# Interaction-network kernel: sixteen tiles of x from DRAM for layer 1, one arrangement of h1, three tiles split on VectorE

## The chip, the cores and the metric
The kernel runs on one core of a Trainium2 chip. The metric is the device time of one execution in microseconds, as the median of several runs. Engines are named PE (TensorE), ACT (ScalarE), DVE (VectorE), POOL (GpSimd) and SP (SyncE, which only issues DMAs here). Each runs its own instruction stream in order and waits on semaphores.

## The reference
A compressed interaction network over x of 512 samples, 32 fields, D = 32. Three layers, each of this form, with h = x in the first:

```python
for i, (W, b) in enumerate(zip(Ws, bs)):
    O = W.shape[0]; H = h.shape[1]
    z = jnp.einsum('bhd,bmd,ohm->bod', h, x, W.reshape(O, H, F))
    z = jax.nn.relu(z + b[None, :, None])
    if i < n_layers - 1:
        half = O // 2
        h, direct = (z[:, :half, :], z[:, half:, :])
    else:
        direct = z
    directs.append(direct)
return jnp.sum(jnp.concatenate(directs, axis=1), axis=-1)
```

Layers 0 and 1 have 128 outputs, 64 of which go on as h and 64 are summed over D ("direct"); layer 2 has one output. All data are float32.

## The kernel before
The 512 x 32 columns (sample, d) are cut into 32 chunks of 512; `i` is the chunk. For each chunk products of rows of h and rows of x are formed elementwise (128 rows by 512 columns make a tile) and contracted with the weights on PE, the sum over tiles in one PSUM bank.

**Granules.** A granule is four tiles, (i, j). Granule (i, 0) is layer 0 of chunk i+1: x times rotated copies of x, where the symmetry of x_h x_m lets four tiles and a small "stack" (made once for two chunks, from `x_pair`) do. Granules (i, 1) to (i, 4) are layer 1 of chunk i: 64 rows of h1 times 32 fields, 2048 products, 16 tiles. Before, h1 lies in PSUM in two arrangements and each is multiplied with eight tiles of x: four near tiles (`xn`, which serve layer 0 too) and four far tiles (`xf`). The near load of a chunk has a fifth tile, the plain fields, which ACT copies to the PSUM tile `shared` (`copy_fields`) as the other factor of layer 0.

**Splitting.** A plain float32 tile costs PE much more than a tile in the reduced form float32r. So most tiles are split in two such parts, hi and lo, and contracted in three matmuls: w_hi x hi (L288), w_lo x hi (L289), w_hi x lo (L300). ACT makes hi (L573), POOL makes lo = prod - hi (L563). `SPLIT = (3, 2, 3, 2, 3)` is how many tiles of each granule go this way. In granules 1 and 3 of chunks from 1 on DVE splits one further tile: it writes the product into the PSUM tile `prod_d` (`multiply_d`, L408), ACT copies it to hi_d (L578), DVE subtracts (`make_lo_d`, L414), and PE uses L293, L294, L296. Tiles that are left go unsplit (L283, two records each in the trace).

**Order.** All orders are written out by hand in each engine's block. DVE may write the products of (i, j) when PE has done (i-1, j) (`granule_done`). ACT's list for a chunk also holds the exits of PSUM: `leave_hidden0` makes h1 of the next chunk out of acc0 (two instructions of 64 rows, L602, for the first arrangement, four of 32 rows, L607, for the second), `leave_direct0` (L613), and `leave1` for layer 1 (L623, L629). PE may write acc0 again only when h1 and direct0 of the chunk that is in it have left. SP has one in-order list of loads; a load that reuses a place waits for the DVE instructions that read it. `xn` has three places, `xf` two. Layer 2 (`layer2`, L337) runs on PE in even chunks after granule 3, on h2 of two chunks, and DVE takes its result in odd chunks (`use_u`).

**Opening.** Chunks 0 and 1 have their layer 0 in `opening`, tile by tile as loads arrive; PE does small idle products (`IDLE_PRODUCTS`) while it waits.

## Time and profile before

| | us |
|---|---|
| median of 3 runs | 518.87 (518.22 to 518.98) |
| profiled execution, time | 518.28 |
| profiled execution, span of its instructions | 516.5 |
| PE busy | 507.9 |
| POOL busy | 480.6 |
| ACT busy | 457.4 |
| DVE busy | 454.6 |
| bytes moved | 86.18 MB, mean 167 GB/s |

The span runs from the first to the last instruction. Starts in a timeline are exact; ends of PE instructions are modelled, so the step from one start to the next is the better measure of what one costs. Small gaps between engines' busy shares and 100% may be waits on others or nothing at all; the chain of waits tells which engine the end of the kernel hangs on at each time.

### The profile page before, as it was taken

To read this page: it belongs to the slowest core of one execution; us is meant where nothing else is said; L and a number is where in the kernel's file an instruction comes from. 1 tells how busy PE (TensorE), PEld (TensorE's weight loads), DVE (VectorE), ACT (ScalarE), POOL (GpSimd) and SP (SyncE) were. 2 spreads that over 40 slices of the span, in tenths; PEclk is the share of its full clock that TensorE was granted. 3 is DMA by queue.
4 is the path that set the end of the run, shared out by engine and by line. 5 is a ranking of instruction groups with operands and counts; after the bars stand their busy time and mean duration, and the time that the engine had idled before them with its cause. 6 is when DMAs were issued, how large, how long until landed. Compare 5 with 4: busy or idle time off the path is not lost.

```text
span 516.5 us, 5766 instructions
## 1 busy us (share of the span) xinstructions
PE 507.9 (98%) x1959; PEld 357.8 (69%) x1959; DVE 454.6 (88%) x379; ACT 457.4 (89%) x574; POOL 480.6 (93%) x167
## 2 busy tenths in 40 slices
PE   8999999999999999999999999999999999999996
PEld 5456776777777777777777777777777777677774
DVE  4999898989989899898989989899898989989782
ACT  1899999999999999999899998989989898998871
POOL 1599999999999999999999999999999999999982
PEclk9999999999999999999999999999999999999999
DMA  8955464343645424464443546424364442542000
GB/s 293 380 198 204 184 225 180 118 153 140 225 183 213 152 109 168 175 225 183 163 147 111 212 183 225 173 111 145 162 225 183 187 151 99 195 183 91 1 0 20
DMA packets 15436, 86.18 MB, mean 167 GB/s; under 512 B 2416, under 2 KB 4720, under 8 KB 7472
## 3 DMA queue, kind: packets, MB, share of 16 engines
q1 hardware_dynamic: 15408, 85.83, 45.2%
q8 instruction: 15, 0.25, 0.2%
q14 instruction: 13, 0.11, 0.1%
HBM read 85.56 MB, written 0.26 MB: 166 GB/s over the span
## 4 chain that ended last, share of the span: by engine, by line
PE 89%; DVE 3%; DMA 2%; issue 2%; ACT 1%; SPq 1%; DVEq 0%; ACTq 0%
PE acc L283 25%; PE acc L289 18%; PE acc L288 17%; PE acc L300 17%; PE acc L294 3%; PE acc L293 3%; PE acc L296 3%; PE u L337 3%; DVE prod L400 3%; DMA xf<-in_x_far 2%; PE acc L366 1%; ACT h L607 1%; SPq L219 0%; ACT hi L573 0%; SPq L223 0%
## 5 line engine op out<-in xcount | busy, mean ns | idle before, releaser
L563 POOL TENSOR_TENSOR lo<-prod,hi 128x1536 fp32r<-128x1536 f32 (+2 forms) x158 | 474.3, 3041 | 11.2 <-ACT hi L573 10.4
L288 PE MATMUL acc<-hi,w_hi 128*128 128x512 f32 x407 | 223.1, 548 | 0.0
L573 ACT ACTIVATE hi<-prod 128x1536 fp32r<-128x1536 f32 (+2 forms) x158 | 202.7, 1298 | 12.5 <-DVE prod L400 11.6
L289 PE MATMUL acc<-hi,w_lo 128*128 128x512 f32 x407 | 160.6, 394 | 0.0
L400 DVE TENSOR_TENSOR prod<-xf,h 128x2048 f32<-128x2048 f32 x64 | 146.1, 2283 | 1.6 <-ACT h L607 1.1
L283 PE MATMUL acc<-prod,w1s 128*128 128x512 f32 x266 | 135.8, 596 | 0.4 <-issue 0.4
L400 DVE TENSOR_TENSOR prod<-xn,h 128x1536 f32<-128x1536 f32 (+1 forms) x64 | 113.0, 1766 | 18.9 <-ACT h L607 16.7
L300 PE MATMUL acc<-lo,w_hi 128*128 128x512 f32 x407 | 120.0, 394 | 0.7 <-POOL lo L563 0.7
L288 PEld LDWEIGHTS acc<-hi,w_hi 128*128 128x128 f32 x407 | 76.7, 188 | 48.5 <-issue 33.8
L289 PEld LDWEIGHTS acc<-hi,w_lo 128*128 128x128 f32 x407 | 76.7, 188 | 48.4 <-issue 37.6
L300 PEld LDWEIGHTS acc<-lo,w_hi 128*128 128x128 f32 x407 | 76.7, 189 | 19.8 <-POOL lo L563 1.1
L607 ACT ACTIVATE h<-acc,b0s 32x512 f32<-32x512 f32 x124 | 79.9, 644 | 3.1
L400 DVE TENSOR_TENSOR prod<-xn,shared 128x2048 f32<-128x2048 f32 x30 | 68.3, 2278 | 0.0
L414 DVE TENSOR_TENSOR lo_d<-prod_d,hi_d 128x512 fp32r<-128x512 f32 x62 | 42.6, 687 | 21.1 <-ACT hi_d L578 21.1
L283 PEld LDWEIGHTS acc<-prod,w1s 128*128 128x128 f32 x266 | 48.9, 189 | 13.8 <-issue 4.4
L602 ACT ACTIVATE h<-acc,b0s 64x512 f32<-64x512 f32 x62 | 40.1, 647 | 16.3 <-PE acc L366 13.1
L408 DVE TENSOR_TENSOR prod_d<-xn,h 128x512 f32<-128x512 f32 x62 | 42.7, 689 | 0.0
L578 ACT ACTIVATE hi_d<-prod_d 128x512 fp32r<-128x512 f32 x62 | 36.8, 593 | 1.1
L283 PE MATMUL acc<-prod,w0s 128*128 128x512 f32 x60 | 30.7, 594 | 1.0 <-ACT h L607 1.0
L623 ACT ACTIVATE h<-acc,b1s 64x512 f32<-64x512 f32 (+1 forms) x33 | 21.8, 663 | 5.9 <-PE acc L300 5.6
L294 PE MATMUL acc<-hi_d,w_lo 128*128 128x512 f32 x62 | 25.0, 403 | 0.0
L293 PE MATMUL acc<-hi_d,w_hi 128*128 128x512 f32 x62 | 24.5, 396 | 0.0
(55 smaller groups left out, 311.4 us busy)
## 6 DMA issues: line engine op xcount, KB each, us to landing
xn<-in_x_near SPq DMA_DIRECT2D x30, 1280.0 KB, 5.4
xf<-in_x_far SPq DMA_DIRECT2D x32, 1024.0 KB, 6.6
xp<-in_x_pair SPq DMA_DIRECT2D x15, 384.0 KB, 7.6
xt<-in_x_cols SPq DMA_DIRECT2D x16, 128.0 KB, 7.5
xn<-in_x_near SPq DMA_DIRECT2D x3, 512.0 KB, 5.9
w1s<-in_w SPq DMA_DIRECT2D x2, 512.0 KB, 9.4
xn<-in_x_near SPq DMA_DIRECT2D x1, 768.0 KB, 9.2
w0s<-in_w SPq DMA_DIRECT2D x1, 384.0 KB, 6.9
```

The source lines that it names most:

```text
L283: mm = pe.matmul(acc[:, :], w[t], prod[:, place, t, :], start=closes[0] and t == parts, stop=closes[1] and not parts and t == GROUP - 1)
L288: pe.matmul(acc[:, :], w_hi[t], hi[:, place, t, :], start=False, stop=False)
L289: pe.matmul(acc[:, :], w_lo[t], hi[:, place, t, :], start=False, stop=False)
L294: pe.matmul(acc[:, :], w_lo[whole], hi_d[:, at, :], start=False, stop=False)
L300: mm = pe.matmul(acc[:, :], w_hi[t], lo[:, place, t, :], start=False, stop=closes[1] and t == parts - 1)
L400: dve.tensor_tensor(prod[:, n % RING, 0:whole, :], fields[:, 0:whole, :], by.unsqueeze(1).broadcast_to([P, whole, CHUNK]), ALU.mult).then_ ...
L408: dve.tensor_tensor(prod_d[:, :], fields[:, GROUP - 1, :], by, ALU.mult).then_inc(prod_d_ready, 1)
L414: dve.tensor_tensor(lo_d[:, dve_place(j), :], prod_d[:, :], hi_d[:, dve_place(j), :].bitcast(F32), ALU.subtract).then_inc(lo_d_ready, 1)
L563: pool.tensor_tensor(lo[:, place, some, :], prod[:, place, some, :], hi[:, place, some, :].bitcast(F32), ALU.subtract).then_inc(lo_ready, 1)
L573: act.activation(hi[:, n % RING, some, :], prod[:, n % RING, some, :], ACT.Copy).then_inc(hi_ready, 1)
L602: act.activation(h1[half * HALF:(half + 1) * HALF, 0, :], acc[0:HALF, :], ACT.Relu, bias=b0s[0:HALF, :]).then_inc(h1_ready, 1)
L607: act.activation(h1[q * FIELDS:(q + 1) * FIELDS, 1, :], acc[of, :], ACT.Relu, bias=b0s[of, :]).then_inc(h1_ready, 1)
```

## The change
- Layer 1 takes one arrangement of h1 and sixteen tiles of x: four near tiles, used for layer 0 too, and twelve others (`xo`, from the new input `x_other`, one place for each of the granules 2 to 4). The far tiles, the second arrangement and its four L607 instructions a chunk are gone. The two places of `h1` now hold two chunks. Near tiles have two places instead of three.
- DVE splits a tile in granules 1, 2 and 3 instead of 1 and 3. `SPLIT` stays.
- hi and lo have a buffer for each granule; ACT makes hi_d in a function of its own, `make_hi_d`; the orders on DVE and ACT are rewritten; `leave1(i)` moves from chunk i+1 to the head of chunk i+2.
- Opening: near tiles of chunk 0 and the weights of layer 0 come in fewer, larger loads; the biases, w2 and pick_b ride with the weights of layer 0.

The core of the diff:

```diff
-ROT = 8
+ROT = 16
-T1 = 2 * ROT
+T1 = ROT
-XN_RING = 3
-XF_RING = 2
+XN_RING = 2
-DVE_GRANULES = (1, 3)
+DVE_GRANULES = (1, 2, 3)
-IDLE_PRODUCTS = ((10, 2, 4, 0), (0, 3, 0, 0))
+IDLE_PRODUCTS = ((13, 0, 2, 0), (0, 2, 0, 0))
...
-        xf = sb("xf", [P, XF_RING, GROUP, CHUNK])
+        xo = sb("xo", [P, GRANULES - 2, GROUP, CHUNK])
...
-            load_near_part(0, 0, NEAR + 1, opening_loaded[0])
-            load_w0(0, slice(0, 1))
-            load_near_part(0, NEAR + 1, NEAR + 2, opening_loaded[1])
-            load_w0(1, slice(1, 3))
+            load_near_part(0, 0, NEAR + 2, opening_loaded[0])
+            load_w0(0, 0, 2 * P * 2)
+            load_w0(1, 2 * P * 2, 2 * P * T0 + SMALL)
             load_near_part(0, NEAR + 2, NEAR_TILES, xn_loaded[0])
-            load_w0(2, slice(3, T0))
...
             for i in range(chunks):
                 if i + XN_RING <= last:
-                    sp.wait_ge(prod_ready, number(i, 3) + 1)
-                    if i:
-                        sp.wait_ge(prod_d_ready, dve_number(i, 3))
+                    sp.wait_ge(prod_ready, number(i, 1) + 1)
+                    if dve_split(i, 1):
+                        sp.wait_ge(prod_d_ready, dve_number(i, 1))
                     load_near(i + XN_RING)
-                if i + XF_RING <= last:
-                    sp.wait_ge(prod_ready, number(i, 4) + 1)
-                    load_far(i + XF_RING)
+                for j in range(2, GRANULES):
+                    if i < last:
+                        sp.wait_ge(prod_ready, number(i, j) + 1)
+                        if dve_split(i, j):
+                            sp.wait_ge(prod_d_ready, dve_number(i, j))
+                        load_other(i + 1, j)
...
-                    pe.wait_ge(h1_ready, 6 * left)
+                    pe.wait_ge(h1_ready, 2 * left)
                     pe.wait_ge(direct0_ready, left)
...
+            def make_hi_d(i, j):
+                if not dve_split(i, j):
+                    return
+                act.wait_ge(prod_d_ready, dve_number(i, j))
+                if i > 1:
+                    act.wait_ge(granule_done, number(i - 1, j) + 1)
+                act.activation(hi_d[:, dve_place(j), :], prod_d[:, :], ACT.Copy).then_inc(hi_d_ready, 1)
...
-            def leave_hidden0(i, which):
+            def leave_hidden0(i):
                 act.wait_ge(granule_done, number(i - 1, 0) + 1)
                 acc = u if i == 1 else acc0
-                if i:
-                    act.wait_ge(prod_ready, number(i - 1, 4 if which else 2) + 1)
+                if i > 1:
+                    act.wait_ge(prod_ready, number(i - 2, 4) + 1)
+                if i > 2:
+                    act.wait_ge(prod_d_ready, dve_number(i - 2, DVE_GRANULES[-1]))
+                for half in range(2):
+                    act.activation(h1[half * HALF:(half + 1) * HALF, i % 2, :], acc[0:HALF, :], ACT.Relu,
+                                   bias=b0s[0:HALF, :]).then_inc(h1_ready, 1)
```

ACT, chunk 2 (an even chunk), from its hi of granule 0 on. Before:

```order
L573 ACTIVATE hi<-prod 128x1536
L573 ACTIVATE hi<-prod 128x1024
L578 ACTIVATE hi_d<-prod_d 128x512
L607 ACTIVATE h<-acc,b0s 32x512 x4
L644 ACTIVATE shared<-xn 128x512
L573 ACTIVATE hi<-prod 128x1536
L623 ACTIVATE h<-acc,b1s 64x512
L629 ACTIVATE direct<-acc,b1s 64x512
L573 ACTIVATE hi<-prod 128x1024
L578 ACTIVATE hi_d<-prod_d 128x512
L573 ACTIVATE hi<-prod 128x1536
L602 ACTIVATE h<-acc,b0s 64x512 x2
```

The same chunk on ACT after the change, from its hi of granule 0 on (L587 is hi, L595 hi_d, L655 `copy_fields`, L620 h1):

```order
L587 ACTIVATE hi<-prod 128x1536
L587 ACTIVATE hi<-prod 128x1024
L595 ACTIVATE hi_d<-prod_d 128x512
L587 ACTIVATE hi<-prod 128x1536
L595 ACTIVATE hi_d<-prod_d 128x512
L655 ACTIVATE shared<-xn 128x512
L587 ACTIVATE hi<-prod 128x1024
L595 ACTIVATE hi_d<-prod_d 128x512
L620 ACTIVATE h<-acc,w_small 64x512 x2
L587 ACTIVATE hi<-prod 128x1536
```

The copy of the fields now stands behind hi_d of granule 2, and h1 of the next chunk ahead of hi of granule 4 in even chunks as well.

DVE, chunk 2, from the layer-0 product on. Before:

```order
L400 TENSOR_TENSOR prod<-xn,shared 128x2048
L400 TENSOR_TENSOR prod<-xn,h 128x1536
L408 TENSOR_TENSOR prod_d<-xn,h 128x512
L400 TENSOR_TENSOR prod<-xf,h 128x2048
L414 TENSOR_TENSOR lo_d<-prod_d,hi_d 128x512
L400 TENSOR_TENSOR prod<-xn,h 128x1536
L408 TENSOR_TENSOR prod_d<-xn,h 128x512
L400 TENSOR_TENSOR prod<-xf,h 128x2048
L414 TENSOR_TENSOR lo_d<-prod_d,hi_d 128x512
```

The same chunk on DVE after the change (L405 products, L413 prod_d, L419 lo_d):

```order
L405 TENSOR_TENSOR prod<-xn,shared 128x2048
L405 TENSOR_TENSOR prod<-xn,h 128x1536
L413 TENSOR_TENSOR prod_d<-xn,h 128x512
L405 TENSOR_TENSOR prod<-xo,h 128x1536
L419 TENSOR_TENSOR lo_d<-prod_d,hi_d 128x512
L413 TENSOR_TENSOR prod_d<-xo,h 128x512
L405 TENSOR_TENSOR prod<-xo,h 128x1536
L419 TENSOR_TENSOR lo_d<-prod_d,hi_d 128x512
L413 TENSOR_TENSOR prod_d<-xo,h 128x512
L405 TENSOR_TENSOR prod<-xo,h 128x2048
L419 TENSOR_TENSOR lo_d<-prod_d,hi_d 128x512
```

Each lo_d stands behind the product of the next granule.

SP in the opening, from the first load of w1 to the first loads that wait for products. Before:

```order
L216 DMA w1s<-in_w 128x1024 x2
L207 DMA xf<-in_x_far 128x2048
L244 DMA b1s<-in_b 128x1
L245 DMA w2s<-in_w 128x64
L246 DMA b2s<-in_b 128x1
L203 DMA xn<-in_x_near 128x2560
L207 DMA xf<-in_x_far 128x2048
L227 DMA xp<-in_x_pair 96x1024
L212 DMA xt<-in_x_cols 128x256 x2
L253 DMA idents<-in_ident 128x128
L254 DMA pick_bs<-in_pick_b 128x4
```

SP in the opening after the change:

```order
L226 DMA w1s<-in_w 128x1024
L217 DMA xo<-in_x_other 128x2048
L226 DMA w1s<-in_w 128x1024
L217 DMA xo<-in_x_other 128x2048 x2
L236 DMA xp<-in_x_pair 96x1024
L222 DMA xt<-in_x_cols 128x256 x2
L256 DMA idents<-in_ident 128x128
L212 DMA xn<-in_x_near 128x2560
L217 DMA xo<-in_x_other 128x2048 x3
```

The near tiles of chunk 2 (L203, now L212) move from ahead of the second far load to behind all loads that need no wait.

## Rows read from the trace of the kernel before
**Rows 1.** The page: busy time, share of the span and instructions by engine.
```profile
PE 507.9 (98%) x1959; PEld 357.8 (69%) x1959; DVE 454.6 (88%) x379; ACT 457.4 (89%) x574; POOL 480.6 (93%) x167
```
**Rows 2.** Windows: stretch, its length, busy us by engine, granted clock, DMA share, GB/s.
```profile
200.00:300.00 100.00, 100.00 (x389) 71.34 (x389) 91.18 (x74) 93.62 (x119) 98.55 (x33) 1.00 0.45 161
```
**Rows 3.** The chain that ended last: start us, us, what.
```profile
207.28 0.86 PE acc L283 x2
...
209.06 0.23 PE acc L293
...
209.53 0.23 PE acc L296
...
216.96 0.91 PE acc L283 x2
...
247.80 0.91 PE acc L283 x2
```
**Rows 4.** Groups by form: busy us, mean ns of one, idle before.
```profile
L563 POOL TENSOR_TENSOR lo<-prod,hi 128x1536 fp32r<-128x1536 f32 x92 | 321.2, 3508 | 8.8 <-ACT hi L573 8.0
L563 POOL TENSOR_TENSOR lo<-prod,hi 128x1024 fp32r<-128x1024 f32 x65 | 156.4, 2408 | 1.6 <-ACT hi L573 1.6
L573 ACT ACTIVATE hi<-prod 128x1536 fp32r<-128x1536 f32 x92 | 136.1, 1481 | 8.4 <-DVE prod L400 8.0
L607 ACT ACTIVATE h<-acc,b0s 32x512 f32<-32x512 f32 x124 | 79.9, 644 | 3.1
L573 ACT ACTIVATE hi<-prod 128x1024 fp32r<-128x1024 f32 x65 | 68.2, 1049 | 4.0 <-DVE prod L400 3.6
L414 DVE TENSOR_TENSOR lo_d<-prod_d,hi_d 128x512 fp32r<-128x512 f32 x62 | 42.6, 687 | 21.1 <-ACT hi_d L578 21.1
L578 ACT ACTIVATE hi_d<-prod_d 128x512 fp32r<-128x512 f32 x62 | 36.8, 593 | 1.1
L613 ACT ACTIVATE direct<-acc,b0s 64x512 f32<-64x512 f32 x31 | 21.3, 687 | 0.8
```
**Rows 5.** Waits of the whole trace: us in total, times, longest.
```profile
DVE lo_d L414 <- ACT hi_d L578: 21.1, 30, 1.0
DVE prod L400 <- ACT h L607: 17.8, 16, 1.2
...
PE acc L300 <- POOL lo L563: 0.7, 1, 0.7
```
**Rows 6.** Timeline of DVE in the opening: start us, us, instruction.
```profile
25.49 2.28 DVE L400 TENSOR_TENSOR prod<-xn,shared 128x2048 f32<-128x2048 f32 x1
27.69 1.75 DVE L400 TENSOR_TENSOR prod<-xn,h 128x1536 f32<-128x1536 f32 x1
29.36 0.69 DVE L408 TENSOR_TENSOR prod_d<-xn,h 128x512 f32<-128x512 f32 x1
29.95 0.69 DVE L446 TENSOR_TENSOR shared<-shared,xp 96x512 f32<-96x512 f32 x1
```
**Rows 7.** Timeline of PE: granule 0 of chunks 2 and 3.
```profile
49.63 1.13 PE L283 MATMUL acc<-prod,w0s 128*128 128x512 f32 x2 [1.03 <-ACT h L607]
...
65.61 1.02 PE L283 MATMUL acc<-prod,w0s 128*128 128x512 f32 x2
```
**Rows 8.** Windows of the opening; the last figure is GB/s.
```profile
4.00:6.00 2.00, 1.72 (x9) 1.45 (x8) 0.89 (x2) 0.00 (x0) 0.00 (x0) 1.00 0.93 318
...
20.00:22.00 2.00, 2.00 (x7) 1.00 (x6) 2.00 (x2) 1.10 (x2) 0.72 (x1) 1.00 1.00 421
...
24.00:26.00 2.00, 1.68 (x7) 0.94 (x5) 2.00 (x2) 1.95 (x4) 2.00 (x3) 1.00 1.14 243
```
**Rows 9.** Chain: first far load; then landing of near loads, 60 to 480 us.
```profile
7.05 11.75 DMA xf<-in_x_far
...
DMA to landing us min/median/max: 5.3/5.4/6.9
```
**Rows 10.** Windows: the end of the span.
```profile
514.00:516.50 2.50, 0.00 (x0) 0.00 (x0) 0.00 (x0) 0.00 (x0) 0.00 (x0) 0.79 0.27 106
```

More of the change, by code:

```diff
@@ L19 @@
 BLOCKS = PAIR // P
-ROT = 8
+ROT = 16
+NEAR_FIRST = 4
+SHIFT = 8
 GROUP = 4
 T0 = GROUP + 2
-T1 = 2 * ROT
+T1 = ROT
 X4, NEAR = 0, 1
@@ L99, in sem @@
             return ctx.enter_context(nc.semaphore(name))
-        w0s = sb("w0s", [P, T0, 2, P])
+        w0_small = sb("w0_small", [P, 2 * P * T0 + SMALL])
+        w0s = w0_small[:, 0:2 * P * T0].rearrange("p (t k o) -> p t k o", k=2, o=P)
         w0a = w0s[:, :, 0, :]
+        small = w0_small[:, 2 * P * T0:]
+        b0s, b1s, b2s = (small[:, k:k + 1] for k in range(3))
+        w2s = small[:, 3:3 + 2 * FIELDS]
+        pick_bs = small[:, 3 + 2 * FIELDS:]
         w1s = sb("w1s", [P, T1, P])
@@ L195, in near_loads, with place, before @@
             return 16 * (i // XN_RING + 1)
-        def far_loads(i):
-            return 16 * (i // XF_RING + 1)
+        def place(j):
+            return (1 + j) % RING
+        def before(i, j):
+            return number(i - 1, j) if i else (0 if j == GRANULES - 1 else None)
         @block.sync
@@ L279, in contract @@
                 n, parts, parts_d = number(i, j), split(i, j), dve_split(i, j)
-                place, whole = n % RING, GROUP - parts_d
+                whole = GROUP - parts_d
                 pe.wait_ge(prod_ready, n + 1)
                 for t in range(parts, whole):
-                    mm = pe.matmul(acc[:, :], w[t], prod[:, place, t, :], start=closes[0] and t == parts,
+                    mm = pe.matmul(acc[:, :], w[t], prod[:, place(j), t, :], start=closes[0] and t == parts,
                                    stop=closes[1] and not parts and t == GROUP - 1)
@@ L719 @@
     lane, quadrant = np.arange(P) % fields, np.arange(P) // fields
-    rotated = [(lane + 4 * t + quadrant) % fields for t in range(ROT)]
-    near = np.stack([lane] + rotated[:GROUP], axis=1)
-    far = np.stack(rotated[GROUP:], axis=1)
+    tiles = [(lane + 2 * t + quadrant // 2) % fields for t in range(ROT)]
+    other = (lane + SHIFT * (quadrant % 2)) % fields
+    near = np.stack([other] + tiles[NEAR_FIRST:NEAR_FIRST + GROUP], axis=1)
     x_near = np.ascontiguousarray(chunked[:, near]).reshape(-1, NEAR_TILES * CHUNK)
-    x_far = np.ascontiguousarray(chunked[:, far]).reshape(-1, GROUP * CHUNK)
+    alone = np.stack([np.stack(tiles[first:first + GROUP], axis=1) for first in LAYER1[1:]])
+    x_other = np.ascontiguousarray(chunked[:, alone]).reshape(-1, GROUP * CHUNK)
     half = fields // 2
@@ L733 @@
     mirrored = np.zeros((P, T0, P), w0.dtype)
-    for s in range(16):
-        m = np.arange(fields)
-        rows = s % 4 * fields + m
-        straight[rows, s // 4] = w0[:, m, (m + s) % fields].T
-        if s:
-            mirrored[rows, s // 4] = w0[:, (m + s) % fields, m].T
+    for t in range(GROUP):
+        for row in range(P):
+            a, b = other[row], tiles[NEAR_FIRST + t][row]
+            straight[row, t] = w0[:, a, b]
+            if a != b:
+                mirrored[row, t] = w0[:, b, a]
     m = np.arange(half)
@@ L748 @@
     w1 = np.zeros((P, T1, P), w1_all.dtype)
-    for j, (which, far_tiles) in enumerate(LAYER1):
+    for j, first in enumerate(LAYER1):
         for t in range(GROUP):
-            h = lane + fields * ((quadrant + which) % 2)
-            w1[:, j * GROUP + t] = w1_all[:, h, rotated[far_tiles * GROUP + t]].T
+            w1[:, j * GROUP + t] = w1_all[:, lane + fields * (quadrant % 2), tiles[first + t]].T
     w2 = np.zeros((2, HALF, 2, fields), np.asarray(L0_rec_W2).dtype)
```

205 lines of the change are left out of this document (95 added, 110 removed).

## Prediction
> **What bounds the kernel now.** I read the page first: TensorE is busy 98% of the span, GpSimd 93%, ScalarE 89%, VectorE 88% [rows 1]. Four engines near their limit mean that averages decide nothing, so next came the busy time of a steady stretch, 200 to 300 us: PE 100.00 of 100, POOL 98.55, ACT 93.62, DVE 91.18 [rows 2]. Then the chain that ended last: from about 50 us it is PE alone, and the same instruction of the pattern recurs at 216.96 and 247.80, 30.84 us for a pair of chunks [rows 3]. So the steady part is PE work end to end, with POOL 1.5% behind. Two things can change the time: how long PE works in a pair, and when PE gets into that dense state.
>
> The opening is different. There the chain runs over DVE products, and PE waits for others: the last such wait ends at 49.63 (1.03 us, for the ACT instruction L607), and chunk 3 starts on PE at 65.61 [rows 7].
>
> **Part 1: one more tile split.** A tile that isn't split costs PE two records, 0.86 us in the chain; one split by DVE costs three records from L293 to L296 of 0.23 to 0.24, 0.70 us together [rows 3]. Granule 2 of chunks 1 to 31 has one tile fewer of the first kind and one more of the second: 0.16 us a chunk, 0.32 a pair, so PE's pair falls from 30.84 to 30.52. Over all 31 chunks that is 5.0 us, if PE stays dense.
>
> **Part 2: do the other engines keep up with 30.52?**
> POOL's splits don't change: six of three tiles and four of two a pair, 6 x 3.51 + 4 x 2.41 = 30.7, less an overlap of some 0.05 at each of ten starts, 30.2; from its busy share it is 0.9855 x 30.84 = 30.4 at most [rows 2, 4]. It fits, with 0.1 to 0.3 to spare.
> ACT loses eight L607 a pair (8 x 0.644 = 5.2 us) and gains two hi_d copies (1.2) [rows 4]: from 28.9 (93.6%) to about 24.9. It has room for waits, about 5 us a pair.
> DVE is the engine that pays. Back to back, a product of four tiles starts 2.20 before the next instruction (25.49 to 27.69), one of three 1.67, one into prod_d 0.60 [rows 6]; a lo_d takes 0.69, since the next instruction mostly waits for it [rows 4]. Before, these make 6 x 2.20 + 4 x 1.67 + 4 x 0.60 + 4 x 0.69 = 25.1; the busy share gives 0.9118 x 30.84 = 28.1 [rows 2], which leaves 3.0 for the stack product, its remainder, v and the sums, and I take 3.4 with the hops between them. After: 4 x 2.20 + 6 x 1.67 + 6 x 0.60 + 6 x 0.69 + 3.4 = 29.9 of 30.52, that is 16.6 for an odd chunk and 13.3 for an even one. DVE fits only if its waits go. It waited 21.1 us for hi_d and 17.8 us for L607 [rows 5]. The second wait goes with L607. The first shrinks, because each lo_d now stands behind a 1.67 us product after its prod_d, while ACT needs 1.05 or 1.48 for hi and then 0.59 for hi_d [rows 4].
>
> The new wait is on ACT. With two places for the near tiles in place of three, SP issues near tiles of chunk i+2 only after the prod_d of granule 1 in chunk i, and copy_fields wants them in the same chunk, ahead of hi of granule 3. The load takes 5.3 to 6.9 us, median 5.4 [rows 9]. In an even chunk ACT gets there 3.7 us after the issue (product 1.67, hi 1.48, hi_d 0.59), so it waits 1.7 us. Queued behind it on ACT are hi and hi_d of granule 3, h1 of the next chunk and hi of granule 4. DVE asks for that hi_d only after lo_d, prod_d and the product of granule 4, 8.1 us after the issue; ACT has it at 5.4 + 0.6 + 1.05 + 0.59 = 7.6. Cover 0.5 us, and 0.6 more from DVE's spare time in a pair: the wait costs nothing while the load takes up to 6.5 us. In odd chunks the stack work puts ACT 5.6 us behind the issue, and it hardly waits. PE is 7 us and more behind DVE, so neither shows there.
>
> DMA: a pair of chunks moves 9.4 MB instead of 5.2. At 421 GB/s, a rate of the opening [rows 8], that is 22.4 us of 30.5. It fits, and a load for the next chunk has about 13 us to land.
>
> **Part 3: the opening.** b0 comes inside a weight load and the first products start some 0.7 us earlier, but this earlier start isn't what later steps wait for. Those are the bytes. Before, near tiles of chunk 2 had a place of their own and lay ahead of DVE's need; its layer-0 product started at 25.49 [rows 6]. Now they go out behind sixteen other loads, since their place is free only after the product of granule 1 of chunk 0: 9.80 MB with them included. The first far tile was the end of 5.64 MB and landed at 7.05 + 11.75 = 18.80 [rows 9]. The other 4.16 MB: 3.83 at 421 GB/s is 9.1 us, and 0.33 in small rows at the 243 GB/s of 24 to 26 us is 1.35 [rows 8]. That gives 29.2; the larger first loads may win back up to 1 us of a stretch that ran at 318 GB/s [rows 8]. I take 28.9. copy_fields adds 0.6 and hops 0.1: DVE starts (1,0) at 29.6, four us later than before. From there DVE is the chain: chunk 1 without v 15.8, chunk 2 13.3, so (3,0) at 58.7. PE may start (3,0) only when direct0 of chunk 3 is out, which ACT writes after the stack: 6.8 to the end of the stack product, 0.6 and 0.7 on ACT, at 66.9 (0.59 for the copy, 0.69 for L613) [rows 4]. PE by its own work would be free at 65.9, as its wait at 49.63 goes with L607. Against 65.61 before: 1.3 us lost. A later or earlier landing shifts this one for one.
>
> By the Trainium skill, "DMA: Bandwidth & Descriptors", section "Bandwidth", loads from HBM are bound near 358 GB/s for a core. By that figure the 4.16 MB would take some 11.6 us or more and the opening would lose about 1.5 us further. The trace is against it: 421 GB/s over a window, and the measurement decides [rows 8].
>
> **The sum.** From (3,0) on, 29 chunks at 0.16: -4.7. Opening: +1.3 (it contains chunks 1 and 2). The tail keeps its instructions. The profiled execution took 518.28 for a span of 516.5: 518.28 + 1.3 - 4.7 = 514.9. It lies 0.6 below the median of the three runs, 518.87, so I forecast 515.5.
>
> **Rivals.**
> A, DVE becomes the bound and it gets slower. If the near load in even chunks takes 7.2 us instead of 5.4 (its row has 6.9 as the most, and traffic grows by four fifths), DVE waits 1.3 a pair and its pair is 31.2. That is 0.36 above PE's old one, 14.5 pairs: +5.2 +1.3, about 525. It decides from 6.5 us, where DVE's pair reaches PE's new one. At 6.9 the pair is 30.9, and 518.87 + 1.3 + 14.5 x 0.06 = 521. For it: DVE at 98%. Against: by bytes the queue is empty when SP issues.
> B, POOL becomes the bound. If it goes on losing about 0.4 a pair waiting for hi, as the trace has it between 98.55 and 100, its pair is 30.6 to 30.8: half the gain or all of it goes, 516.5 to 520. Against: those waits came behind L607, and PE waited for POOL once in the whole trace, 0.7 us [rows 5]: it had a lead, so a pause in POOL needn't reach PE.
> C, the opening costs more: near tiles land at 31, or PE's clock drops in a wait of some 2 us at (1,0), as it reads 0.79 in the idle last stretch [rows 10]. Loss 3 to 4: 517 to 518.5.
> D, the opening costs nothing, as the bytes come 1.3 us sooner: 514.
> E, loads are held down by the memory side. At the 318 GB/s of 4 to 6 us all along [rows 8] the 3.83 MB take 12.0 us instead of 9.1: 518.4, and a pair's 9.4 MB take 29.6 of 30.5, just inside. The rule cited above is of this kind; by its figure the time would lie between this and the forecast.
>
> **Chances.** Forecast, 514.2 to 516.8: 0.50. A 0.16, B 0.12, C 0.11, D 0.08, E 0.03. A difference under about 0.2% (1.0 us) can't be told from no change by a measurement of this kernel. Faster takes the forecast, D, half of C and half of B: 0.70. Same takes the other halves and E, 0.14; slower is A, 0.16. The range 513.2 to 521.0 holds all but the larger part of A, with 1 us below D for an opening that gains more.
>
> **What would show it.** Right: a pair period on PE of 30.5; no L607; PE's last wait before about 67 us on direct0 (L626), (3,0) starting at 66 to 68; ACT waiting in even chunks for in_x_near, 1.5 to 2 us; DVE 96 to 98% busy in 200 to 300, POOL 99%; near landing 5.3 to 6.4. Wrong: PE waits in the steady part, naming prod or hi_d (A) or lo (B); layer 0 of chunk 2 on DVE well before 28 or after 31 (D, C); a granted clock under 1.00 before 60 us.

## The result, and the profile after

| | before | after |
|---|---|---|
| median, us | 518.67 (4 runs, 518.22 to 518.98) | 512.27 (4 runs, 511.61 to 512.49) |
| profiled execution, us | 518.28 | 512.46 |
| its span | 516.5 | 510.7 |

The ratio of the times is 0.9875, with a 95% interval of 0.9858 to 0.9892. The kernel is faster, as forecast, but by 6.4 us and not by the forecast's 3.4; 512.27 lies below the low end of the range, 513.2. Two slow executions among the runs below, of 721 and 1039 us, are left out of the medians and ratios. In the rows of after, L288 is an unsplit tile, L293/L294 the matmuls on hi, L305 those on lo, L298/L299/L301 a tile split by DVE, L342 layer 2.

The page after (busy us, share of the span, instructions), for [rows 1]:

```profile
PE 499.7 (98%) x1986; PEld 361.5 (71%) x1986; DVE 477.2 (93%) x440; ACT 396.1 (78%) x477; POOL 480.3 (94%) x167
```

The steady window of after, for [rows 2] (stretch, length, busy PE, PEld, DVE, ACT, POOL, clock, DMA share, GB/s):

```profile
200.00:300.00 100.00, 100.00 (x402) 73.37 (x401) 98.37 (x91) 81.90 (x100) 100.00 (x34) 1.00 0.87 314
```

DVE went from 91.18 to 98.37, ACT from 93.62 to 81.90, POOL from 98.55 to 100.00, and PE is still busy all the time. So the change in the steady part must be read from what PE does in a pair of chunks. The chain that ended last, of after, for [rows 3] (start us, us, what; first an all-split granule 2 of an odd chunk, then granule 3, then the instruction that recurs):

```profile
206.37 0.86 PE acc L288 x2
207.24 0.23 PE acc L293
...
209.29 0.23 PE acc L293
...
212.01 0.86 PE acc L288 x2
...
215.79 0.91 PE acc L288 x2
...
246.10 0.91 PE acc L288 x2
```

The pair is 246.10 - 215.79 = 30.31 us, where it was 30.84. Granule 2 takes 212.01 - 209.29 = 2.72 us for twelve matmuls, 0.227 each. The prediction reckoned with 0.233 (0.70 for three).

Waits of after, for [rows 5] (us in total, times, longest):

```profile
ACT shared L655 <- DMA xn<-in_x_near: 32.0, 17, 2.9
```

Groups of after by form, for [rows 4] (busy us, mean ns | idle before):

```profile
L577 POOL TENSOR_TENSOR lo<-prod,hi 128x1536 fp32r<-128x1536 f32 x92 | 323.9, 3546 | 4.2 <-ACT hi L587 3.9
L577 POOL TENSOR_TENSOR lo<-prod,hi 128x1024 fp32r<-128x1024 f32 x65 | 158.6, 2442 | 1.8 <-ACT hi L587 1.8
L419 DVE TENSOR_TENSOR lo_d<-prod_d,hi_d 128x512 fp32r<-128x512 f32 x93 | 63.6, 684 | 1.1 <-ACT hi_d L595 1.0
```

DVE's wait for hi_d fell from 21.1 us in 62 instructions to 1.0 in 93, because each lo_d now stands behind another product. POOL lost 8.8 us waiting ahead of its three-tile splits and now loses 4.2. ACT waits for near tiles instead, 32.0 us, and PE hardly shows it: between (3,0) and 500 us its only gap over 0.1 us is one of 0.12.

The opening of after, for [rows 6, 7]. DVE, ACT and PE timelines (start us, us, instruction [idle before, releaser]):

```profile
29.09 2.29 DVE L405 TENSOR_TENSOR prod<-xn,shared 128x2048 f32<-128x2048 f32 x1 [3.76 <-ACT shared L655]
```

```profile
55.11 0.60 ACT L655 ACTIVATE shared<-xn 128x512 f32<-128x512 f32 x1 [1.87 <-DMA xn<-in_x_near]
...
65.22 0.59 ACT L608 ACTIVATE stack<-shared 96x512 fp32r<-96x512 f32 x1 [0.25 <-DVE shared L449]
65.83 0.69 ACT L626 ACTIVATE direct<-acc,w_small 64x512 f32<-64x512 f32 x1
```

```profile
66.62 1.10 PE L288 MATMUL acc<-prod,w_small 128*128 128x512 f32 x2 [0.53 <-issue]
...
502.90 0.86 PE L305 MATMUL acc<-lo,w_hi 128*128 128x512 f32 x3
...
506.83 0.51 PE L397 MATMUL shared<-w_small,v 128*128 128x4 f32 x2 [0.72 <-DVE v L556]
```

DVE waits 3.76 us for the near tiles of chunk 2 and starts at 29.09. Chunk 3 starts on PE at 66.62, as soon as direct0 (L626) is out at 66.52; before it was 65.61.

Windows of after, for [rows 8] (same columns as above), and the landing of near loads between 60 and 480 us, for [rows 9]:

```profile
4.00:6.00 2.00, 2.00 (x14) 1.98 (x13) 0.82 (x2) 0.00 (x0) 0.00 (x0) 1.00 1.01 407
20.00:22.00 2.00, 2.00 (x8) 1.15 (x7) 1.72 (x1) 1.18 (x2) 1.43 (x1) 1.00 0.99 410
24.00:26.00 2.00, 2.00 (x9) 1.30 (x8) 1.33 (x1) 1.61 (x3) 2.00 (x3) 1.00 1.15 433
```

```profile
DMA to landing us min/median/max: 5.3/5.5/6.1
```

**Where the 5.8 us of the spans lie.** Take three stretches on PE: up to (3,0), from there to the start of the last lo matmuls, and the rest. Before: 65.61, 443.51 (509.12 - 65.61), 7.38. After: 66.62, 436.28 (502.90 - 66.62), 7.80. So the opening lost 1.01, the 29 chunks gained 7.23 (0.249 a chunk), and the end lost 0.42, all of it behind the last matmul (510.7 - 506.83 = 3.87 against 3.43), where only the output's copy and store are left. The end is no firm loss: in the experiments below, whose ends are the same as that of after, it takes from 7.3 to 7.6 us. The gain a chunk is half as large again as the 0.16 of the prediction. Most pairs of after take 30.31, a few early ones up to 30.59; with 30.31 throughout it would be 0.265 a chunk.

### The profile page after: what moved, and what is told of

The parts are those of the page before. It is cut to its first block, busy times and chain, and to the rows that moved or that the text cites. A ratio compares the mean times of both kernels' runs of the same rounds, so it can differ in the third digit from the quotient of the medians.

```text
span 510.7 us, 6050 instructions
## 1 busy us (share of the span) xinstructions
PE 499.7 (98%) x1986; PEld 361.5 (71%) x1986; DVE 477.2 (93%) x440; ACT 396.1 (78%) x477; POOL 480.3 (94%) x167
## 4 chain that ended last, share of the span: by engine, by line
PE 89%; DVE 4%; DMA 4%; issue 1%; ACT 1%; POOL 1%; SPq 0%; DVEq 0%
PE acc L288 20%; PE acc L305 17%; PE acc L293 17%; PE acc L294 17%; PE acc L299 4%; PE acc L298 4%; PE acc L301 4%; PE u L342 3%; DVE prod L405 3%; DMA xo<-in_x_other 2%; DMA xn<-in_x_near 1%; PE acc L371 1%; POOL lo L577 1%; PE acc L331 0%; ACT hi L587 0%
## 5 line engine op out<-in xcount | busy, mean ns | idle before, releaser
L587 ACT ACTIVATE hi<-prod 128x1536 fp32r<-128x1536 f32 (+2 forms) x158 | 205.8, 1303 | 38.2 <-DVE prod L405 37.3
L293 PE MATMUL acc<-hi,w_hi 128*128 128x512 f32 x407 | 211.1, 519 | 0.3 <-ACT hi L587 0.3
L405 DVE TENSOR_TENSOR prod<-xo,h 128x1536 f32<-128x1536 f32 (+1 forms) x96 | 186.1, 1938 | 2.7 <-DMA xo<-in_x_other 1.4
L294 PE MATMUL acc<-hi,w_lo 128*128 128x512 f32 x407 | 159.7, 392 | 0.0
L305 PE MATMUL acc<-lo,w_hi 128*128 128x512 f32 x407 | 119.4, 393 | 2.3 <-POOL lo L577 2.3
L293 PEld LDWEIGHTS acc<-hi,w_hi 128*128 128x128 f32 x407 | 76.4, 188 | 43.9 <-issue 26.7
L294 PEld LDWEIGHTS acc<-hi,w_lo 128*128 128x128 f32 x407 | 76.6, 188 | 42.1 <-issue 30.3
L288 PE MATMUL acc<-prod,w1s 128*128 128x512 f32 x204 | 104.2, 596 | 0.0
L305 PEld LDWEIGHTS acc<-lo,w_hi 128*128 128x128 f32 x407 | 76.1, 188 | 20.7 <-POOL lo L577 3.9
L405 DVE TENSOR_TENSOR prod<-xn,shared 128x2048 f32<-128x2048 f32 x30 | 68.3, 2278 | 3.8 <-ACT shared L655 3.8
L419 DVE TENSOR_TENSOR lo_d<-prod_d,hi_d 128x512 fp32r<-128x512 f32 x93 | 63.6, 684 | 1.1 <-ACT hi_d L595 1.0
L595 ACT ACTIVATE hi_d<-prod_d 128x512 fp32r<-128x512 f32 x93 | 55.3, 595 | 5.1 <-DVE prod_d L413 3.8
L405 DVE TENSOR_TENSOR prod<-xn,h 128x1536 f32<-128x1536 f32 (+1 forms) x32 | 56.5, 1764 | 1.4 <-PE acc L305 1.1
L413 DVE TENSOR_TENSOR prod_d<-xo,h 128x512 f32<-128x512 f32 x62 | 43.2, 696 | 5.7 <-DVE lo_d L419 0.5
L620 ACT ACTIVATE h<-acc,w_small 64x512 f32<-64x512 f32 x62 | 40.0, 645 | 8.0 <-PE acc L333 4.8
L288 PEld LDWEIGHTS acc<-prod,w1s 128*128 128x128 f32 x204 | 37.3, 189 | 9.9 <-issue 3.2
L655 ACT ACTIVATE shared<-xn 128x512 f32<-128x512 f32 x30 | 18.0, 601 | 33.1 <-DMA xn<-in_x_near 32.0
L299 PE MATMUL acc<-hi_d,w_lo 128*128 128x512 f32 x93 | 36.4, 392 | 0.0
L298 PE MATMUL acc<-hi_d,w_hi 128*128 128x512 f32 x93 | 36.3, 390 | 0.0
L301 PE MATMUL acc<-lo_d,w_hi 128*128 128x512 f32 x93 | 36.2, 389 | 0.0
L288 PE MATMUL acc<-prod,w_small 128*128 128x512 f32 x60 | 30.8, 594 | 0.6 <-issue 0.5
```

Of the source, the lines that this page charges most:

```text
L288: mm = pe.matmul(acc[:, :], w[t], prod[:, place(j), t, :], start=closes[0] and t == parts, stop=closes[1] and not parts and t == GROUP - 1)
L293: pe.matmul(acc[:, :], w_hi[t], hi[j][:, t, :], start=False, stop=False)
L294: pe.matmul(acc[:, :], w_lo[t], hi[j][:, t, :], start=False, stop=False)
L298: pe.matmul(acc[:, :], w_hi[whole], hi_d[:, at, :], start=False, stop=False)
L299: pe.matmul(acc[:, :], w_lo[whole], hi_d[:, at, :], start=False, stop=False)
L301: pe.matmul(acc[:, :], w_hi[whole], lo_d[:, at, :], start=False, stop=False)
```

## The experiments

Ratios are against the kernel before, with 95% intervals. "Pair" is the recurrence on PE, as above.

### One tile back: is the whole gain in granule 2?

```diff
-DVE_GRANULES = (1, 2, 3)
+DVE_GRANULES = (1, 3)
```

> The changed kernel with DVE splitting a tile in granules 1 and 3 only, so that granule 2 has its unsplit tile back; everything else stays. Theory P (the price in the prediction, 0.16 us a chunk): PE's pair of chunks goes from 30.31 to 30.63 and the time from 512.3 to 516.9. Theory N (an unsplit tile also slows the matmuls of its granule, 0.25 us a chunk): pair 30.80 to 30.84, time 519.0 to 520.0. Under N the opening's loss of 1.1 us stays, so the time comes out above the kernel before.

```profile
208.22 0.86 PE acc L288 x2
...
211.14 0.86 PE acc L288 x2
```

518.98 us, ratio 1.0002 (0.9990 to 1.0015), pair 30.76. The result is that of theory N and not of P. So without the third DVE split the rest of the change (sixteen tiles, new loads, one arrangement, new orders) gives nothing in the time, and the replaced tile is worth (30.76 - 30.31) / 2 = 0.22 a chunk or a little more. The pair of 30.76 is itself 0.08 under the 30.84 of before; so 0.04 a chunk come with the rest of the change. Part of it is in granule 1, shown here: from 208.22 + 0.86 to 211.14 nine float32r matmuls step at 0.229, although granule 2 has its unsplit tile again.

### The unsplit tile of granule 3: last, and left out

In the first kernel it stands behind the lo matmuls of its granule:

```diff
+                unsplit_last = j == 3 and 0 < i
-                for t in range(parts, whole):
+                for t in range(parts, whole if not unsplit_last else parts):
...
+                if unsplit_last:
+                    for t in range(parts, whole):
+                        mm = pe.matmul(acc[:, :], w[t], prod[:, place(j), t, :], start=False, stop=False)
```

In the second it is left out for chunks from 1 on, so the sum lacks one tile; all other work stays:

```diff
-                for t in range(parts, whole):
+                for t in range(parts, parts if j == 3 and i else whole):
```

> The changed kernel with the unsplit tile of granule 3 contracted last in its granule instead of first, so that it stands next to the unsplit tile of granule 4. If the extra cost of an unsplit tile comes from each change between the two forms of matmul, one change fewer in a chunk saves up to 0.05 us, 1.5 us in all (510.8). If it comes from having such a tile at all, or from the granule's other matmuls, the time stays at 512.3 within 0.3.

```profile
207.79 0.23 PE acc L294
...
209.88 0.23 PE acc L294
...
212.60 0.23 PE acc L294
...
214.64 0.86 PE acc L310 x2
```

511.77 us, ratio 0.9867 (0.9851 to 0.9884): 0.5 us below after, pair about 30.25. The ranges of the two kernels overlap (511.69 to 512.04 and 511.61 to 512.49), so the time alone is weak evidence; the pair is steady. There are now 30 steps in a row without an unsplit tile, and they are not all short: the nine of granule 1 take 2.09 us, 0.232 each, the 21 of granules 2 and 3 take 4.76, 0.227 each.

> The changed kernel without the unsplit tile of granule 3 in chunks from 1 on: this part of layer 1 is left out, so PE has 0.86 to 0.91 us less work a chunk. It asks what is the next bound. POOL was 100% busy between 200 and 400 us with a pair of 30.29 us: if POOL is the next bound, the pair stays at 30.2 to 30.3, PE waits for lo, and the time is 511.0 to 512.3. If POOL and DVE could follow, the pair would fall to 28.5 and the time to 486. In granules 2 and 3, without an unsplit tile, matmuls should step by 0.227 us (theory N: they do so in any granule that has none), against 0.231 to 0.232 if the step has nothing to do with it.

511.35 us, ratio 0.9856 (0.9836 to 0.9876). PE's work fell by 0.9 us a chunk and the time by 0.9 us in all. The steady window and PE's wait in that kernel:

```profile
200.00:300.00 100.00, 96.36 (x391) 70.42 (x390) 98.35 (x90) 81.91 (x99) 100.00 (x34) 1.00 0.85 312
```

```profile
PEld acc L305 <- POOL lo L577: 13.1, 32, 2.3
```

The 13.1 us are waits of weight loads; the matmuls themselves wait for lo 3.9 us in all. PE's idle time is nearly all in one gap a pair, ahead of granule 0 of odd chunks, and it ends when direct0 leaves on ACT, as in the opening:

```profile
248.37 0.68 ACT L626 ACTIVATE direct<-acc,w_small 64x512 f32<-64x512 f32 x1
```

```profile
249.15 0.67 PE L288 MATMUL acc<-prod,w_small 128*128 128x512 f32 x1 [1.13 <-issue]
```

What bounds the kernel is read from the chain that ended last, which in this stretch is POOL alone:

```profile
198.06 63.92 POOL lo L577 x21
```

Its ten splits of a pair take 30.22 to 30.25 us from start to start where nothing disturbs them. So POOL is the next bound, at a pair of 30.25, and DVE at 98.35 is next to it: rival B's engine was within some hundredths of a microsecond of deciding. The pair of 30.25 with the unsplit tile last stands at this bound too, so it may hide a part of what that order saves on PE. The granule without an unsplit tile prices both kinds of tile in this kernel: from its start to that of the next granule 2.04 us pass, in place of 2.95 (0.91 for the unsplit tile), and against the 2.72 of granule 2 a DVE-split tile costs 0.68, so one in place of the other is worth 0.23.

### Does DMA traffic cost anything?

The x_other tiles are loaded for chunks 0 and 1 only; later chunks multiply the old ones, so their products are not the reference's:

```diff
-                        load_other(i + 1, j)
+                        if i == 0:
+                            load_other(1, j)
...
-                    dve.wait_ge(xo_loaded[j - 2], 16 * (i + 1))
+                    dve.wait_ge(xo_loaded[j - 2], 16 * (min(i, 1) + 1))
```

> The changed kernel with the tiles of granules 2 to 4 loaded for chunks 0 and 1 only; later chunks read the old tiles, so most of the input of layer 1 is left out, and 3.1 MB a chunk with it. If the tripled traffic costs nothing in the steady part (prediction), the pair stays at 30.3 us and the time at 512.3 within 0.4. If the traffic slows POOL, DVE or the near load, POOL's 3.51 us and PE's pair fall, and the time by 1 us or more. The near load should land in 5.3 to 5.5 us all the same.

```profile
200.00:300.00 100.00, 100.00 (x402) 73.45 (x401) 98.35 (x91) 82.24 (x100) 100.00 (x34) 1.00 0.31 108
```

512.05 us, ratio 0.9878 (0.9862 to 0.9895). 108 GB/s or 314 GB/s: no engine differs by more than 0.4 points, the pair stays 30.31. Traffic costs nothing that shows (0.2 us in the time, inside the spread of the runs), and it is no cause of the short steps.

### The near load: sooner in the opening, later in the steady part

SP issues the near tiles of chunk 2 ahead of the second pair load, and columns and ident go behind the loads of chunk 1:

```diff
-            sp.wait_ge(stack_prod_ready, 1)
-            load_pair(1, slice(0, STACKED))
-            load_xt(0)
-            load_xt(1)
-            sp.dma_start(idents[:, :], ident).then_inc(final_loaded, 16)
             for i in range(chunks):
                 if i + XN_RING <= last:
...
                     load_near(i + XN_RING)
+                if i == 0:
+                    sp.wait_ge(stack_prod_ready, 1)
+                    load_pair(1, slice(0, STACKED))
+                if i == 1:
+                    load_xt(0)
+                    load_xt(1)
+                    sp.dma_start(idents[:, :], ident).then_inc(final_loaded, 16)
```

> The changed kernel with SP's list of the opening in another order: near tiles of chunk 2 go out ahead of the pair load, and x_cols and the identity after the loads of chunk 1. That takes 0.72 MB from ahead of them. Theory of the prediction (the opening hangs on the landing of the near tiles of chunk 2, one for one): layer 0 of chunk 2 starts on DVE at 26.9 instead of 29.1, granule 0 of chunk 3 on PE 1.5 to 2.2 us earlier than 66.6, time 510.1 to 510.8. Rival (the opening is bound by PE and POOL there anyway): under 0.5 us of gain, 511.8 to 512.3.

```profile
27.46 2.29 DVE L407 TENSOR_TENSOR prod<-xn,shared 128x2048 f32<-128x2048 f32 x1 [2.05 <-ACT shared L657]
```

```profile
65.11 0.67 PE L290 MATMUL acc<-prod,w_small 128*128 128x512 f32 x1
```

510.28 us, ratio 0.9840 (0.9825 to 0.9854). DVE's start moved from 29.09 to 27.46 (1.63), (3,0) on PE from 66.62 to 65.11 (1.51), the median from 512.27 to 510.28 (1.99). The landing of this one load sets the opening, close to one for one. In this kernel PE has no gap left ahead of (3,0) (its last matmul before ends at 65.11), so there (3,0) waits for PE's own work and no longer for the load. The remaining 0.5 of the 1.99 lies behind (3,0), where after had its few longer pairs, and in the end.

The other way, the near load from chunk 2 on is held until the product of granule 2:

```diff
-                    sp.wait_ge(prod_ready, number(i, 1) + 1)
+                    sp.wait_ge(prod_ready, number(i, 2 if i > 1 else 1) + 1)
```

> The changed kernel with the load of the near tiles held until the product of granule 2 (from chunk 2 on), 1.75 us later than now. This sets rival A of the prediction in motion: the load behaves as one of 5.5 + 1.75 = 7.2 us. By the prediction's working hi_d of granule 3 is ready 9.5 us after the product of granule 1 in even chunks, DVE asks for it at 8.1, and its pair grows from 29.8 to about 31.2: time 525, with DVE waiting for hi_d (L419) 1.3 to 1.4 us a pair. Rival: the engines behind have more slack than that (PE stood 7 us behind DVE), the pair stays under 30.5 and the time under 515.

530.8 us, ratio 1.0236 (1.0219 to 1.0253). The same kernel once more, for its trace:

> The kernel of e6_near_late again, for its trace (530.9 us as timed, where the working said 525). If the working has the right mechanism, DVE waits for hi_d of granule 3 (L419) in even chunks; if more than 1.4 us a pair, its wait has a second source, either the h1 exit queued behind the copy on ACT or DVE's layer-0 product, which needs the copied fields.

531.47 us, one execution. Its ACT timeline, one pair apart, and DVE's wait:

```profile
248.31 0.60 ACT L655 ACTIVATE shared<-xn 128x512 f32<-128x512 f32 x1 [3.54 <-DMA xn<-in_x_near]
...
279.73 0.60 ACT L655 ACTIVATE shared<-xn 128x512 f32<-128x512 f32 x1 [3.36 <-DMA xn<-in_x_near]
```

```profile
DVE lo_d L419 <- ACT hi_d L595: 20.9, 29, 1.9
```

The pair is 31.42 here (other pairs are up to 1 us longer). No engine is busy throughout any more (between 200 and 300 us PE 96.44, POOL 95.59, DVE 93.83); the waits that pass from ACT to DVE and on to PE pace it. A wait of 3.4 in place of 1.9 us costs 1.1 a pair: rival A's mechanism is real and this near, but in the steady part of the changed kernel the load landed within 6.1 us and it did not decide. DVE waits for hi_d 20.9 us, 1.4 a pair as worked out; about 1 of it is ahead of lo_d of granule 3 in even chunks, the rest in odd ones. It costs more than I expected (525 us): 17.2 us behind (3,0), 1.2 a pair, and 2.2 ahead of it, which I had not counted.

### The parts of the change in the kernel before

First the third DVE split alone, with hi and lo buffers per granule and DVE's new order, on the kernel before with both arrangements of h1 (the core of the edit):

```diff
-DVE_GRANULES = (1, 3)
+DVE_GRANULES = (1, 2, 3)
...
-        hi = sb("hi", [P, RING, MOST, CHUNK], F32R)
+        hi = [sb(f"hi{j}", [P, MOSTS[j], CHUNK], F32R) for j in range(GRANULES)]
...
-                if dve_split(i, j):
-                    multiply_d(i, j, fields, h1[:, which, :])
...
+                    layer1_d(i, 2)
...
+                    if i:
+                        make_lo_d(i, 2)
+                    layer1_d(i, 3)
```

> The kernel before with only the third split on DVE: both arrangements of h1 and its eight small exits a pair stay on ACT, hi and lo get a buffer for each granule, and DVE's order is that of the changed kernel. PE alone would gain 0.24 us a chunk (511.0). Theory: without the relief of ACT it can't be had. ACT's 28.9 us a pair become 30.1 and DVE's 28.1 become 29.8, to which its waits for h1 and hi_d (2.5 us a pair before) come: pair of 31 to 32.3, time 521 to 541. Rival: ACT and DVE just fit, pair 30.4, time 512 to 514; then the single arrangement of h1 was not what made the gain possible.

```profile
208.76 1.10 PE acc L283 x2
...
243.39 1.10 PE acc L283 x2
```

```profile
PEld acc L283 <- ACT h L624: 52.1, 22, 4.2
PE acc L283 <- ACT h L624: 42.8, 22, 3.8
DVE lo_d L414 <- ACT hi_d L593: 35.4, 30, 1.6
...
DVE prod L400 <- ACT h L624: 32.0, 31, 1.3
```

576.25 us, ratio 1.1121 (1.1104 to 1.1138), pair 34.63. The split with DVE's new order and ACT's old one makes the kernel 11% slower: PE and DVE wait for L624, the second arrangement. I had expected 521 to 541, so the direction was right and the size far too small. The chain that ended last shows why waits don't merely add: it runs from DVE's products over L624 to PE and back to DVE. ACT is busy only 86.87% between 200 and 300 us, which points to the place of L624 in ACT's list, behind the stack, rather than to ACT's work as a sum; another order on ACT was not tried.

Then the same with one arrangement, and the kernel before with one arrangement and nothing else. Here the far granules multiply the first arrangement, so that part of layer 1 is other than the reference's, at the same work on PE, DVE and POOL:

```diff
+                if which:
+                    return
...
-                        act.activation(h1[half * HALF:(half + 1) * HALF, 0, :], acc[0:HALF, :], ACT.Relu,
+                        act.activation(h1[half * HALF:(half + 1) * HALF, i % 2, :], acc[0:HALF, :], ACT.Relu,
```

> The kernel before with one arrangement of h1 only: the second one and its four 32-row ACT instructions a chunk are left out, the two places of h1 hold two chunks, and granules of far tiles multiply the first arrangement (so part of layer 1 is not what the reference computes; the amount of work on PE, DVE and POOL is the same). Theory Q (the shorter f32r steps on PE, 0.227 in place of 0.232 us, come with the second arrangement's ACT instructions going): the pair of chunks on PE falls from 30.84 towards 30.76, the value of the changed kernel with two DVE splits, and the time to about 516.5 with the PE wait of 1.03 us at 49.63 gone too. Theory R (they come from something else in the changed kernel): pair stays 30.84, only the opening gains, about 517.7.

517.43 us, ratio 0.9973 (0.9963 to 0.9983). Pair 30.84; (3,0) starts at 64.84. ACT lost 8 instructions a pair and PE's steady part did not move by a hundredth: 508.36 - 64.84 = 443.52, before 443.51.

> The kernel before with the third DVE split, hi and lo buffers for each granule and DVE's order of the changed kernel, and now with one arrangement of h1 (granules of far tiles multiply the first arrangement, so part of layer 1 is not what the reference computes). Against the same kernel with both arrangements (576.25) this tells whether the arrangement made the pair 34.6 us: if so the pair falls to PE's work. Theory Q: f32r steps settle at 0.227 in granule 2, pair 30.3, 510 to 511.5. Theory R: steps stay at 0.232, pair 30.5, 513 to 514.5. If the arrangement was not the cause, it stays above 530.

```profile
206.44 0.23 PE acc L288
...
209.23 0.86 PE acc L283 x2
...
213.02 0.91 PE acc L283 x2
```

512.37 us, ratio 0.9870 (0.9857 to 0.9884), pair 30.52. From (3,0) at 63.26 to the last lo matmuls at 502.15 are 438.89 us: 4.62 less than before, 0.159 a chunk. This is the step of the prediction to the hundredth, in a kernel where granule 2 takes 209.23 - 206.44 = 2.79 us, 0.2325 a matmul. It also shows that with these orders the second arrangement was what kept the third split out (its four ACT instructions and the waits ahead of them, which went together and were not told apart), and that it is not what makes the short steps of after. Its time is that of after, 512.27: after's shorter steps (2.6 us over the 29 chunks) and its later (3,0), 66.62 against 63.26, largely cancel.

### What makes the f32r matmuls step at 0.227?

First a shift of everything behind the first weights, by 228 bytes a partition in the changed kernel and by 284 in the kernel before (by the declared sizes):

```diff
-        w0_small = sb("w0_small", [P, 2 * P * T0 + SMALL])
+        w0_small = sb("w0_small", [P, 2 * P * T0 + 128])[:, 0:2 * P * T0 + SMALL]
```

```diff
+        sb("pad", [P, 71])
         w1s = sb("w1s", [P, T1, P])
```

> The changed kernel with the weights of layer 0 in an SBUF tensor of 6144 + 512 bytes a partition instead of 6144 + 284, so that all tensors behind it (w1, the split weights, hi, lo) begin at multiples of 512 bytes as they do in the kernel before. Matmuls of split tiles step by 0.227 us in granules 1 and 2 of the changed kernel and by 0.231 to 0.232 in the kernel before, and in e7_before_three even where a granule has no unsplit tile. Theory L (the place in SBUF makes the difference): granule 2 takes 2.78 us instead of 2.72, granule 1 2.95 instead of 2.93, the pair 30.45 to 30.5, time 514 to 515.5, near the prediction. Theory S (something else of the new order makes it): no change, 512.3 within 0.4.

512.52 us, ratio 0.9881 (0.9865 to 0.9898).

> The kernel before with 284 unused bytes behind the weights of layer 0, so that all tensors behind them begin where the changed kernel's would. Theory L: granule 1 falls from 2.95 to 2.93 us, the pair from 30.84 to 30.76, the time by 1.0 to 1.3 us to 517.3. Theory S: no change, 518.6 within 0.4.

518.68 us, ratio 0.9999 (0.9989 to 1.0009). The shift does nothing in either kernel. A larger move in the changed kernel, hi, lo, hi_d and lo_d ahead of the weights:

```diff
+        lo = [sb(f"lo{j}", [P, MOST[j], CHUNK], F32R) for j in range(GRANULES)]
+        hi_d = sb("hi_d", [P, len(DVE_GRANULES), CHUNK], F32R)
+        lo_d = sb("lo_d", [P, len(DVE_GRANULES), CHUNK], F32R)
+        hi = [sb(f"hi{j}", [P, MOST[j], CHUNK], F32R) for j in range(GRANULES)]
         w0_small = sb("w0_small", [P, 2 * P * T0 + SMALL])
```

> The changed kernel with hi, lo, hi_d and lo_d laid ahead of the weights in SBUF, in another order. Theory P (the relative place of the buffers and the weights sets the step of the f32r matmuls): pair on PE moves from 30.31 towards 30.5, 514 to 515.5. Otherwise 512.3, pair 30.31.

```profile
211.94 0.23 PE acc L293
...
214.74 0.86 PE acc L288 x2
...
218.53 0.91 PE acc L288 x2
...
249.13 0.91 PE acc L288 x2
```

517.26 us, ratio 0.9969 (0.9957 to 0.9981). The same instructions in the same order, and five of the 6.4 us are gone. Granule 2 is back at 2.80 us, the pair is 30.60, and the 29 chunks take 508.38 - 68.29 = 440.09 us, 3.8 more than in after; another 1.7 lie ahead of (3,0), where ACT waited up to 3.8 us for a near load. That is rival A's mechanism at work once: between 20 and 60 us the near loads landed in 6.3 to 7.3 us here, DVE waited 1.25 for hi_d, and PE had a gap of 1.57 ahead of (3,0) in place of 0.53. So of the 5 us 3.8 are steps on PE and the rest lies in the opening. That part is the less certain: kernels whose opening is the same as in after start (3,0) between 66.5 and 67.4, and how the place of the buffers would delay a landing is not shown. Two finer moves, the order of the hi and lo buffers among themselves, and a gap of 2048 bytes a partition behind the weights:

```diff
-        hi = [sb(f"hi{j}", [P, MOST[j], CHUNK], F32R) for j in range(GRANULES)]
+        hi = [sb(f"hi{j}", [P, MOST[j], CHUNK], F32R) for j in reversed(range(GRANULES))][::-1]
```

```diff
+        gap = sb("gap", [P, CHUNK])
         idents = sb("idents", [P, P])
```

> The changed kernel with the five hi buffers laid in the reverse order in SBUF, and the five lo buffers too; nothing else moves except the small difference of their sizes. If the f32r step is set by where a granule's own hi and lo lie, it leaves granules 1 and 2 (0.227 us now) and the pair leaves 30.31, to between 30.4 and 30.6: 513.5 to 517. If only the place of the whole group against its neighbours counts, steps, pair and time stay: 512.3.

> The changed kernel with an unused 2048 bytes a partition between the weights' hi and lo parts and all that is laid out behind them (x tiles, prod, hi, lo): the distance of the weights from the rest changes, all else keeps its distances. If the step depends on the distance of weights and moving data, the pair leaves 30.31 and the time 512.3 by 1 us or more, in either direction. If it depends on distances within x, prod, hi and lo alone, 512.3 stays.

```profile
208.69 0.23 PE acc L294
...
211.41 0.86 PE acc L289 x2
```

512.01 us, ratio 0.9867 (0.9851 to 0.9884), and 512.06 us, ratio 0.9875 (0.9850 to 0.9901): pair 30.31 and 30.30, steps as in after (the rows are of the kernel with the gap: 2.72 us for granule 2). So the large move costs 3.8 us of steps on PE, and small moves don't; which property of the large move does it, the place on one side or the other of the weights or another one, wasn't told apart, since it shifts all that lies between too. And the layout doesn't explain the short steps of after. By the declared sizes, the kernel with one arrangement and three splits has prod, hi, lo, hi_d and lo_d exactly where the gap puts them in the changed kernel, and its weights 284 bytes lower, a shift that did nothing in the kernel before. It has the stretch of 21 too, and steps at 0.232 where the other steps at 0.227. What else differs between these two (where x lies, the loads, the orders of SP and ACT) was not taken apart: the cause of the short steps stays open.

### The version that beats both

Both edits above, the near load sooner and the unsplit tile of granule 3 last, together:

> The order of SP's opening loads from e2_near_first together with the unsplit tile of granule 3 last from e3_f_last. They gained 2.0 and 0.5 us apart. POOL's pair of 30.29 is now the bound, and e3's gain is in PE's work, so up to 0.5 us may be lost: 509.7 to 510.3.

509.21 us (509.12 to 509.49), ratio 0.9823 (0.9809 to 0.9838), pair about 30.25. The two gains of 2.0 and 0.5 add up, with 0.5 more, which is below the expected 509.7 and about the spread between runs.

## Why the prediction missed its range

**What failed** is one term of Part 1: "0.16 us a chunk", and with it the pair of 30.52. The mechanism was right, and the kernel with one arrangement and three splits gives 0.159. But in the changed kernel the gain came to 0.249 a chunk, 7.23 us for 4.7 (for the exchange of the tile by itself, against the changed kernel with the tile back, 0.22). The missing 0.09 a chunk is mostly in matmuls that were not changed: the 21 f32r steps of granules 1 and 2 shrank from 0.232 to 0.227 each, 0.1 us a chunk. Why they did is not shown: a kernel with the same stretch without an unsplit tile, and with these buffers in places that differ only by shifts that did nothing, steps at 0.232. I took 0.23 to 0.24 in [rows 3] as fixed, gave it no bound on either side, and so the range had no room below. Moving buffers turns 0.249 into 0.118. A bound of 0.25 for this term would have moved the low end of the range by 2.6 us, from 513.2 to 510.6, and the range would have held the time.

**Part 2 held.** DVE was put at 29.9 of a pair (its terms add up to 29.96) and was 98.37% busy, 29.8 of 30.31. The wait for in_x_near in an even chunk was put at 1.7 and is 1.87, with DVE's wait for hi_d at 1.0 us in all. POOL's pair was put between 30.2 and 30.4, and its own pace is 30.25. The share of 100.00% doesn't show that by itself: with pairs of 30.52 (one arrangement, three splits) and 30.60 (moved buffers) on PE, POOL is also 100.00% busy between 200 and 300 us, working off what it is behind at 30.2 to 30.3 a pair. So PE's shorter work ended just above where POOL's begins. A further cut of PE's work would have brought next to nothing, as leaving out granule 3's unsplit tile shows.

**Part 3 held in its total.** (1,0) on DVE: 29.6 forecast, 29.09 measured; (3,0) on DVE 58.7 and 58.37; direct0 out 66.9 and 66.52; loss +1.3 and +1.01. PE was expected to wait for direct0 after its own work, and the gap of 0.53 ahead of L288 is that. The totals agree within 0.5 us at every step, but one cause was left out: the small loads ahead of the near load cost 1.6 us of the opening, and could be moved.

**The tail** was taken as unchanged and lost 0.42 in this execution. Kernels with the same end have 7.3 to 7.6 us there, where before has 7.38, so most of it is no part of the change.

**The base.** The sum gave 514.9 and I went up to 515.5 for the median of the runs; with a fourth run that median is 518.67, so 0.2 of the step had no ground. It didn't decide.

**The rivals.** A: the mechanism exists and costs 18.5 us when the load is held back to the next product, but here the load landed at 5.3 to 6.1 us from 60 us on, under the 6.5 from which it decides (before that at up to 6.6). B: half true; POOL has no idle time left and is the bound for any further step, but it kept up. C and D: the opening came between them. E: the loads were not held to 318; the same window from 4 to 6 us has 407 now, and a third of the traffic changed nothing in the steady part. By the Trainium skill, "DMA: Bandwidth & Descriptors", section "Bandwidth", about 358 GB/s is what each core gets when both cores of an HBM domain stream, and a core alone moved 425 GB/s for 16 MB. Here one core runs, and the windows shown have 407, 410 and 433 GB/s, so the trace agrees with the figure for a core alone; the prediction had taken the shared figure as the bound for a core.

## What to carry to other kernels

When a change pays only if every engine just keeps up, price each part alone: here a third split cost 11% with the old arrangement and ACT's old order, gained 0.16 us a chunk without the second arrangement, and the kernel that does it for real starts (3,0) about 3 us later, of which an earlier issue of one load gives back 1.5. A sum of small differences of matmul steps needs a bound for the step itself: between kernels with the same matmuls it moved by 2 to 3% (0.227, 0.232, 0.234), once with the layout of SBUF and once for a reason that stayed open. And where an engine stands at 98 to 100%, ask first whether the gain forecast ends before its own pair length: past POOL's 30.25 us no further saving on PE would have shown. To see such a floor, take the engine's work from start to start, not its busy share.
